# K built in turned form one slot later, and the scores in two halves added in the bank

**Profiler page.** One profiled execution on the slowest core, in us unless ns is written; L12 is line 12 of the kernel. 1 busy time (PEld: TensorE's weight loads), 2 busy tenths in 40 slices (PEclk: granted clock), 3 DMA queues, 4 the chain that ended last, 5 costly groups with the idle time before them and its releaser, 6 DMA issues.

```text
span 1178.7 us, 21731 instructions
## 1 busy us (share of the span) xinstructions
PE 1167.7 (99%) x6062; PEld 993.4 (84%) x6062; DVE 899.5 (76%) x3112; ACT 850.0 (72%) x1954; POOL 504.5 (43%) x1559
## 2 busy tenths in 40 slices
PE   9999999999999999999999999999999999999997
PEld 8888888888888888888888888888888888888885
DVE  5477777777777777787777777777777787777786
ACT  5467777777777777777777777776776776776767
POOL 0334444444444444444444444434434444434446
PEclk9999999999999999999999999999999999999999
DMA  5213223223223223223223223223223223223222
GB/s 191 82 58 111 88 90 115 88 94 111 88 93 111 89 92 113 88 92 113 89 90 114 88 90 110 93 89 114 89 89 116 89 88 116 88 88 114 81 80 71
DMA packets 77000, 114.79 MB, mean 97 GB/s; under 512 B 9552, under 2 KB 25552, under 8 KB 76880
## 3 DMA queue, kind: packets, MB, share of 16 engines
q1 hardware_dynamic: 76880, 113.41, 29.1%
HBM read 79.76 MB, written 33.62 MB: 96 GB/s over the span
## 4 chain that ended last, share of the span: by engine, by line
PE 97%; DMA 1%; SPq 1%; DVE 0%; POOL 0%; issue 0%; ACT 0%; POOLq 0%
PE v_ps L402 29%; PE hu_ps L388 20%; PE s_ps L442 15%; PE hu_ps L392 12%; PE kv_ps L431 7%; PE l_ps L458 7%; PE s_ps L422 2%; PE s_ps L477 1%; DMA xt<-xt_dram 1%; PE s_ps L402 0%; PE hu_ps L442 0%; PE s_ps L376 0%; SPq L297 0%; POOL rstd L1178 0%; PE setup_ps L388 0%
## 5 line engine op out<-in xcount | busy, mean ns | idle before, releaser
L402 PE MATMUL v_ps<-vo_w,ht 128*128 128x512 f32 x1512 | 376.8, 398 | 0.0
L402 PEld LDWEIGHTS v_ps<-vo_w,ht 128*128 128x128 f32 x1512 | 274.6, 188 | 52.2
L388 PE MATMUL hu_ps<-ht,u_hi 128*128 128x512 f32 x1016 | 274.4, 392 | 0.0
L388 PEld LDWEIGHTS hu_ps<-ht,u_hi 128*128 128x128 f32 x1016 | 182.9, 189 | 31.4
L442 PEld LDWEIGHTS s_ps<-hu,ht 128*128 128x128 f32 x1500 | 196.3, 191 | 9.7
L442 PE MATMUL s_ps<-hu,ht 128*128 128x256 f32 x1500 | 199.5, 283 | 0.0
L392 PE MATMUL hu_ps<-ht,u_lo 128*128 128x512 f32 x635 | 186.4, 391 | 0.0
L933 DVE SCALAR_TENSOR_TENSOR work<-kv_ps,xn 128x512 f32<-128x512 f32 x124 | 85.8, 692 | 128.9 <-PE kv_ps L431 128.9
L776 DVE TENSOR_TENSOR hu<-hu_ps,hu 128x512 fp32r<-128x512 f32 x254 | 173.1, 682 | 3.1 <-ACT hu L602 3.1
L626 ACT ACTIVATE hu<-hu_ps 128x512 fp32r<-128x512 f32 x248 | 147.8, 596 | 3.2 <-PE hu_ps L392 3.1
L685 ACT ACTIVATE w1s<-w1f,rstd 128x128 fp32r<-128x128 f32 x125 | 50.3, 402 | 131.3 <-POOL rstd L1118 131.2
(11 more groups left out here) (233 smaller groups left out, 1984.6 us busy)
## 6 DMA issues: line engine op xcount, KB each, us to landing
xt<-xt_dram SPq DMA_DIRECT2D x128, 256.0 KB, 3.7
xn<-x_dram SPq DMA_DIRECT2D x128, 256.0 KB, 3.9
out_dram<-rows SPq DMA_DIRECT2D x128, 256.0 KB, 3.2
norm_cols<-norm_scratch SPq DMA_DIRECT2D x124, 64.0 KB, 2.9
norm_scratch<-norm_turned SPq DMA_DIRECT2D x124, 0.5 KB
xt<-w_lang_dram SPq DMA_DIRECT2D x4, 256.0 KB, 3.5
work<-w_grav_dram SPq DMA_DIRECT2D x1, 1024.0 KB, 7.9
xn<-w_v_dram SPq DMA_DIRECT2D x1, 1024.0 KB, 10.2
```

What stands on the lines that cost most here:

```text
L388: pe.matmul(ps[:, :], u_hi[:, kind, d, c, :], ht[:, 0, (m // C) % 2, d, :, :], start=(d == 0), stop=False)
L402: mm = pe.matmul(v_bank(m)[:, :], ht[:, a, (m // GROUP) % 2, c, m % GROUP, :], vo_w[:, b, c, :], start=(c == 0 and (a, b) == VALUE_PASSES[0]),
```

**Starting point.**

| what | value |
| --- | --- |
| median of 3 runs | 1180.47 us (1180.08 to 1180.71) |
| the profiled execution: time, span | 1180.6 us, 1178.7 us |
| PE busy, share of the span | 1167.7 us, 99% |
| PEld busy | 993.4 us, 84% |
| DVE busy | 899.5 us, 76% |
| ACT busy | 850.0 us, 72% |
| POOL busy | 504.5 us, 43% |
| chain that ended last | PE 97%, DMA 1%, SPq 1% |
| granted TensorE clock | 0.999 of full speed |

**Reference program.**

```python
# x: (128, 128, 512), adj: (128, 128) symmetric, all float32; for each of the 128 graphs:
z_l = x @ W_lang.T;  z_g = x @ W_grav.T;  v = x @ W_V.T
zn  = z_l / maximum(norm(z_l), 1e-8)
A_l = maximum(zn @ zn.T, 0) * not_eye
d2  = maximum(sq + sq.T - 2 * z_g @ z_g.T, 0)          # sq = rowsum(z_g ** 2)
A_g = exp(-d2 / (2 * sigma ** 2)) * not_eye
K_l = A_l * adj / maximum(rowsum(A_l * adj), 1e-8)     # K_g from A_g in the same way
K   = w_l * K_l + (1 - w_l) * K_g
x1  = layernorm(x + (K @ v) @ W_O.T)
out = layernorm(x1 + adj.T @ x1 + bias)
```

**Change tried.** K is built in turned form. DVE scales the columns of the unmasked matrices by coefficients that come as a row, adds the two, and multiplies by the turned mask (adj transposed, a new input). The row of coefficients is block-turned by DVE, written to DRAM and read back broadcast. The turn of K on TensorE goes away for graphs 0 to 122 (the END - 1 = 123 first), and the split of K reads it from SBUF one slot later. The first score pass takes high times high and high times low in one matmul of 512 columns, into the two halves of the bank; ACT copies the second half out, and DVE adds it to the first half in the bank before ACT copies the sum. The lists of ACT, DVE, POOL and TensorE are in new orders. Left out below: allocations, waits of the set-up, and small changes of waits. Graph 123 keeps its turn on TensorE, and the last four graphs their old form.

```diff
+        def gauss_tile(g):
+            return adj if g < END and g % 2 else gauss
...
             for m in range(B + 4):
+                if 1 <= m < END:
+                    sp.wait_ge(coef_turn, m)
+                    sp.dma_start(coef_dram[(m - 1) % 2].rearrange("k (c n) -> c k n", c=C),
+                                 coef_turned[0:P:32, :, :]).then_inc(coef_out, 16)
                 if m < END:
                     sp.wait_ge(block_turned, m + 1)
                     sp.dma_start(norm_dram[m % 2], norm_turned[0:P:32, m % 2, :]).then_inc(norm_out, 16)
                 if m < END - C and m % C == C - 1:
                     load_chunk(m + 2 * C)
+                if 1 <= m < END:
+                    sp.wait_ge(coef_out, 16 * m)
+                    if m >= 2:
+                        sp.wait_ge(k_set, m - 1)
+                    sp.dma_start(coef_rows[:, :, :], coef_dram[(m - 1) % 2].rearrange("k n -> (k n)").partition_broadcast(P)).then_inc(coef_in, 16)
                 if m < END:
                     sp.wait_ge(norm_out, 16 * (m + 1))
-                    if m >= 2:
-                        sp.wait_ge(edges_l, m - 1)
-                    sp.dma_start(norm_cols[:, m % 2, :], norm_dram[m % 2].rearrange("c n -> (c n)").partition_broadcast(P)).then_inc(norm_in, 16)
+                    if m >= 1:
+                        sp.wait_ge(link_set, m)
+                    sp.dma_start(norm_cols[:, :], norm_dram[m % 2].rearrange("c n -> (c n)").partition_broadcast(P)).then_inc(norm_in, 16)
...
+                if 2 <= g < END:
+                    pe.wait_ge(link_set, g - 1)
+                    pe.wait_ge(gauss_exp, g - 1)
                 for c in range(C):
                     if g % GROUP == 0 and c == C - 1:
                         pe.wait_ge(hu_lo[1], g + GROUP)
+                    if g < END:
+                        pe.matmul(s_bank(g)[:, :].rearrange("p (b l n) -> p b l n", b=2, n=P),
+                                  ht[:, 0, (g // GROUP) % 2, c, g % GROUP, :],
+                                  hu[:, :, (g // GROUP) % 2, c, g % GROUP, :, :], start=(c == 0), stop=(c == C - 1))
+                        mm = pe.matmul(s_bank(g)[:, 0:2 * P], ht[:, 1, (g // GROUP) % 2, c, g % GROUP, :],
+                                       hu[:, 0, (g // GROUP) % 2, c, g % GROUP, :, :],
+                                       start=False, stop=(c == C - 1), skip_group_check=True)
+                        continue
...
             for m in range(END):
-                if m >= 2:
-                    mix_values(m - 2)
                 score(m)
                 project_ahead(m, 0)
                 if m >= 3:
                     aggregate(m - 3)
+                if m >= 2:
+                    mix_values(m - 2)
                 project_ahead(m, 1)
                 turn_scores(m)
-                if m >= 1:
-                    turn_k(m - 1)
                 if m + 1 < END:
...
+            def half_copy(g):
+                act.wait_ge(p_mm, g + 1)
+                act.activation(p_tile(g)[:, 0:2 * P], s_bank(g)[:, 2 * P:4 * P], ACT.Copy).then_inc(half_out, 1)
             def p_copy(g):
-                act.wait_ge(p_mm, g + 1)
+                if g < END:
+                    act.wait_ge(p_sum, g + 1)
+                else:
+                    act.wait_ge(p_mm, g + 1)
                 act.activation(p_tile(g)[:, 0:2 * P], s_bank(g)[:, 0:2 * P], ACT.Copy).then_inc(p_out, 1)
...
             def kt_high(g):
-                act.wait_ge(kt_mm, g + 1)
+                if g < END - 1:
+                    act.wait_ge(k_set, g + 1)
+                    if g >= 2:
+                        act.wait_ge(kv_mm, g - 1)
+                    act.activation(kt[:, 0, g % 2, :], kmat[:, :], ACT.Copy).then_inc(kt_hi, 1)
+                    return
+                act.wait_ge(kt_mm, g - END + 2)
                 act.activation(kt[:, 0, g % 2, :], s_bank(g)[:, 0:P], ACT.Copy).then_inc(kt_hi, 1)
...
             for m in range(END):
+                half_copy(m)
+                if m >= 2:
+                    kt_high(m - 2)
                 p_copy(m)
-                if m >= 2:
-                    centred_high(m - 2)
-                v_high(m)
-                if m >= 2:
-                    square_1(m - 2)
-                hu_high(m, 0)
                 lower(m)
                 if m >= 4:
                     y_out(m - 4)
-                hu_high(m, 1)
-                if m >= 1:
-                    kt_high(m - 1)
-                distance_exp(m)
+                hu_high(m, 0)
+                v_high(m)
                 if m >= 3:
                     square_2(m - 3)
+                if m >= 2:
+                    centred_high(m - 2)
+                hu_high(m, 1)
+                if m >= 2:
+                    square_1(m - 2)
+                distance_exp(m)
                 split_next(m, 0)
                 split_next(m, 1)
                 if 2 <= m < END - 1:
                     w1s_high(m - 2)
                 split_next(m, 2)
                 split_next(m, 3)
+            kt_high(END - 2)
...
+            def add_half(g):
+                dve.wait_ge(half_out, g + 1)
+                dve.tensor_tensor(s_bank(g)[:, 0:2 * P], s_bank(g)[:, 0:2 * P], p_tile(g)[:, 0:2 * P], ALU.add).then_inc(p_sum, 1)
...
             def kt_low(g):
                 dve.wait_ge(kt_hi, g + 1)
-                rest(kt[:, 1, g % 2, :], s_bank(g)[:, 0:P], kt[:, 0, g % 2, :]).then_inc(kt_lo, 1)
+                if 2 <= g < END - 1:
+                    dve.wait_ge(kv_mm, g - 1)
+                rest(kt[:, 1, g % 2, :], kmat[:, :] if g < END - 1 else s_bank(g)[:, 0:P], kt[:, 0, g % 2, :]).then_inc(kt_lo, 1)
...
+            def links(g):
+                p = g % 2
+                dve.wait_ge(norm_in, 16 * (g + 1))
+                dve.wait_ge(turned, g + 1)
+                if g >= 2:
+                    dve.wait_ge(k_set, g - 1)
+                dve.scalar_tensor_tensor(edges[:, p, 0, :], s_bank(g)[:, 0:P], 0.0, norm_cols[:, :],
+                                         ALU.max, ALU.mult).then_inc(link_set, 1)
+            def l_degree(g):
+                p = g % 2
+                dve.wait_ge(link_set, g + 1)
+                dve.wait_ge(edges_g, g + 1)
+                dve.scalar_tensor_tensor(edges[:, p, 1, :], edges[:, p, 0, :], 0.0, mask[:, :],
+                                         ALU.max, ALU.mult, accum_out=degree[:, p, 0:1]).then_inc(edges_l, 1)
+            def turn_coef(g):
+                dve.wait_ge(coef_set, g + 1)
+                if g >= 1:
+                    dve.wait_ge(coef_out, 16 * g)
+                dve.transpose(coef_turned[:, :, :].rearrange("p k n -> p (k n)"),
+                              coef[:, g % 2, :].unsqueeze(2).broadcast_to([P, 2, 32])).then_inc(coef_turn, 1)
+            def scale_g(g):
+                dve.wait_ge(coef_in, 16 * (g + 1))
+                if g >= 1:
+                    dve.wait_ge(k_set, g)
+                dve.scalar_tensor_tensor(kmix[:, :], gauss_tile(g)[:, :], 1.0, coef_rows[:, 1, :],
+                                         ALU.min, ALU.mult).then_inc(g_scaled, 1)
+            def scale_l(g):
+                p = g % 2
+                dve.wait_ge(coef_in, 16 * (g + 1))
+                dve.wait_ge(edges_l, g + 1)
+                dve.scalar_tensor_tensor(edges[:, p, 0, :], edges[:, p, 0, :], inv_norm[:, p:p + 1], coef_rows[:, 0, :],
+                                         ALU.mult, ALU.mult).then_inc(l_scaled, 1)
+            def k_sum(g):
+                dve.wait_ge(g_scaled, g + 1)
+                dve.wait_ge(l_scaled, g + 1)
+                dve.tensor_tensor(kmix[:, :], kmix[:, :], edges[:, g % 2, 0, :], ALU.add).then_inc(mix_l, 1)
+            def k_masked(g):
+                dve.wait_ge(mix_l, g + 1)
+                if g >= 1:
+                    dve.wait_ge(kt_hi, g)
+                    dve.wait_ge(kt_lo, g)
+                dve.tensor_tensor(kmat[:, :], kmix[:, :], mask_t[:, :], ALU.mult).then_inc(k_set, 1)
...
             for m in range(END):
                 if m >= 2:
-                    add_x(m - 2)
+                    scale_g(m - 2)
                 if m >= 1:
-                    l_edges_by_row(m - 1)
+                    links(m - 1)
+                if m >= 2:
+                    scale_l(m - 2)
+                if m >= 1:
+                    l_degree(m - 1)
+                if m >= 2:
+                    k_sum(m - 2)
                 if m >= 3:
                     w1s_low(m - 3)
-                diagonals(m)
+                if m >= 2:
+                    k_masked(m - 2)
                 if m >= 1:
                     invert(m - 1)
+                add_half(m)
+                if m >= 1:
+                    turn_coef(m - 1)
+                if m >= 2:
+                    kt_low(m - 2)
+                diagonals(m)
+                split_ht(m + C)
+                if m >= 3:
+                    add_bias(m - 3)
+                turn_norm(m)
```

(91 more changed lines are left out.)

**Estimate beforehand.** The norm row's ring through DRAM was to bound the kernel: 8.8 us, plus about 0.2 us for ACT's splits, given as some 8.95 us a slot, slower by 0.07 us times 124, 9 us: 1188 us, range 1162 to 1218.

**After the run.** New time over old: 1.0652, so slower.

The kernel takes 1257.03 us after the change (median of 3 runs, 1256.14 to 1259.04), against 1180.47 us: a ratio of 1.0652 with a 95% interval of 1.0631 to 1.0673. It became slower by 77 us.

A forecast was written before the change was run, and what follows sets the result against it.

The forecast's parts named there:

- a ring through DRAM: Norm row from its turn through DRAM and DVE's list to the next turn: 8.8 us, no shorter than the slot.
- 4.2 us of work: DVE's links, five short operations, inversion, halves' sum, copy, diagonals, 512-element split and bias, added up to about 4.2 us.
- a trip of 4.6 us: Norm row from its turn at 606.43, read issued at 608.21 and landing 3.0 us later, to its use: 4.6 us.
- the 0.2 us that were added for ACT: ACT's four splits of 0.62 us in each fourth slot delay the half copy: about 0.2 us a slot on average.
- the median landing: The broadcast read of the norm row lands 3.0 us after its issue.
- 8.95: Forecast slot, some 8.95 us: slower by 0.07 us times 124, 9 us.
- way to the other side: DVE's operations follow closer than added up, the ring fits, TensorE alone sets the pace: 1164 us; faster had chance 0.36.
- TensorE's saving: Less work on TensorE: 0.14 us a slot, some 17 us over 123 slots, about 1163 us if TensorE stays the bound.
- the halves: Scores on TensorE keep 3,072 columns in 8 matmuls instead of 12: gain of 0.04 us of their 1.59 us.
- the turn of K: Turn dropped from TensorE: lasts 0.27 us, but neighbouring turns start 0.11 us apart, so worth about 0.1 us.
- DVE's additional work: Eight operations for four that go, some 1.1 us a slot, lifting DVE from 76% to about 88% busy.

**Why the prediction missed.**

The direction, slower, was right, and for the reason that had been named, a ring through DRAM that no longer fits into a slot; but the chance given to it was 0.51. The time, 1188 us in a range of 1162 to 1218 us, was not right.

- The main cause of the 77 us is that after the change a slot is as long as a ring, a chain of waits that comes back to the same instruction list one slot later, and no longer as long as TensorE's work. Two rings are longer than a slot of the old kernel (8.85 us). One sets the time: it goes from the turn of the norm row through DRAM to the links (the first operation on the returned row), through the short operations on K, the sum of the halves, the copy and the diagonals to the next turn, 9.45 us. The other lies just below: from the values through the scores, halves, diagonals and that turn to the low part of the values, for which the next values wait, 9.14 us where the first ring was cut. When nothing waited for the rows any more the kernel took 1223.7 us, and when the values had a second bank as well (both rings cut) 1168.2 us, with the same number of instructions on every compute engine.
- The step that failed is the length of the norm row's ring. It was put at 8.8 us, 4.2 us of work and a trip of 4.6 us; it measured 9.45 us, 4.61 us and 4.84 us (1.66 us to the read's issue, 3.18 us from there to the use). The missing 0.65 us times 123 slots is 80 us; the 0.2 us that were added for ACT and did not come hid a part of it.
- The trip had been taken from one slot and the median landing; on average of 63 slots it is 0.2 us longer. Most of that comes from each fourth slot, in which the transfer of x for a later chunk is issued ahead of the read: there the read was issued 1.86 us after the turn and used 3.42 us later, in the other slots 1.59 us and 3.10 us, and the slot took 9.85 us against 9.32 us. That the transfer ahead is the reason was not tested by itself.
- The work had been followed without POOL, on DVE from the links to the inversion, and from the diagonals through the 512-element split and the bias to the turn. The ring leaves DVE twice for POOL: for the floor of the degrees ahead of the inversion, and for the floor and the power of the squared norms ahead of the turn. Between 300 and 900 us DVE stood idle 0.10 us a slot at the first and 0.15 us at the second. In the slot from 602 to 613 us it was done with K at 604.20 and inverted at 604.31, when POOL's floor had ended, and had added the bias at 607.11 and turned the row at 607.25, when POOL's power had ended. The 4.2 us were not split into their operations, so the rest of the missing 0.41 us cannot be put to single ones.
- Two small slips in the sum change nothing in this: 8.8 and 0.2 us make 9.0 us, not 8.95, and against the slot of 8.85 us that is 19 us, not 9, which is still far from 77 us.
- The ring through the values was not seen. The prediction's way to the other side, TensorE alone setting the pace once the norm row's ring fits, left it out: with the rows no longer waited for, the time was still 1223.7 us, 3.7% above the kernel before.
- The cost of ACT's splits, put at 0.2 us a slot, did not show. The half copy waited for the scores and not for ACT: ACT stood idle 124.7 us ahead of it, until TensorE had the scores. In the slots with four splits it began 0.04 us after the scores' end, as in the others. These slots are the long ones named above, but by the trip: their work from links to turn was 4.57 us, against 4.62 us in the others.
- TensorE's saving was put at 0.14 us a slot. With both rings cut, a slot took 8.75 us by the issues of the transfers, 0.10 us less than before, and the whole 1168.2 us where 1163 us had been worked out. Its two terms came out: the halves, put at 0.04 us, gave 0.03 us (1.40 us against 1.43 us from the first score to the next projection), and the turn of K, put at 0.1 us, gave 0.11 us (0.14 us against 0.25 us from the first turn to the first value). The values up to the next group took 0.04 us longer.
- DVE's additional work, put at 1.1 us a slot, was 145 us over 124 slots, 1.17 us. It was rightly not called the bound: with both rings cut DVE was 88% busy and TensorE set the time.
- Neither part is innocent. The scores in two halves alone, in the old orders, took 1236.9 us; the new K alone, with the scores in three passes again but in the new orders, took 1249.4 us. The new orders were not run apart from the new K, so what they cost by themselves is not shown. The costs do not add up to 77 us, since a slot is as long as its longest ring, and taking one piece out of a ring helps only until the next wait on it.

**What to carry to other kernels.**

In a software pipeline with fixed lists, follow each chain that returns to the same list one slot later, through DRAM, small operations and freed banks, and add it up over an average of slots: if it is longer than the slot, it sets the time, whatever the busy shares say. Look for the second-longest ring before moving an operation out of the longest: DVE's 512-element split, moved behind the turn of the norm row and so out of the first ring, lengthened the one through the values, and the kernel took 1259.2 us; with a second bank for the values, which cut that other ring, it took 1223.2 us, 34 us less than after the change. Operations that are cheap for a busy engine are not cheap on such a ring.

**What the runs showed of the hardware.**

POOL's one-column operations take very different times by what DVE does beside them. The floor of the squared norms took 212 ns before, 510 ns after the change and 213 ns with DVE's 512-element split moved away; the negated mean that then lay beside the split went from 208 to 519 ns. In the slot from 602 to 613 us after the change the floor ended at 606.57 us, 0.07 us after the split (605.81 plus 0.69 us). The floor of the degrees took 310 ns before and 566 ns after; in the same slot it ended at 604.27 us, 0.07 us after DVE's product with the turned mask (603.92 plus 0.28 us). The split and this product read two tensors from SBUF each, while the bias, which ran beside the power, reads PSUM and one tensor; the power took 567 ns before and after. The Trainium skill, page "SBUF — State Buffer", section "SBUF: two separate sides", says that DVE and GpSimd share one pair of SBUF ports, that a DVE operation with two SBUF inputs can hold it for its whole length, and that the other then waits. The durations above agree; the waiting at the ports is itself in no trace.
